# Sixteen steps of the last block joined to the second group, and two reordered endings

## What was changed

The last block's first 16 steps are no longer its own chunks. They are loaded and multiplied with the second group, as a fourth block of its first four chunks (1 MB each, 512 columns), and 12 chunks of three blocks follow. VectorE adds them into a fourth block of the sums; this is folded right after the fourth chunk, and after the second group two more matmuls add the block's share of the product with W and of the degree to last_ps. The last group keeps 48 steps in 14 chunks (it had 64 in 18). The places at which TensorE makes the neighbour part and the degrees of a group are kept, counted in chunks of the following group. In the endings of the first two groups relu and the squares move from ScalarE to VectorE, and the statistics go ahead of eps_m. In the last chain cross_terms goes ahead of the wait for norm_sq, own_var becomes a scalar_tensor_tensor, and the subtraction of the mean from y is an instruction of its own ahead of the wait for std.

```diff
--- before.py
+++ after.py
...
-GROUPS = (4, 3, 1)
-STEPS = ((4,) * 16, (4,) * 16, (2, 2) + (4,) * 14 + (2, 2))
-LAST = len(GROUPS) - 1
-BASE = [sum(GROUPS[:g]) for g in range(len(GROUPS))]
+SETS = (4, 3, 1)
+LAST = len(SETS) - 1
+START = [sum(SETS[:g]) for g in range(len(SETS))]
+JOINT_STEPS = 16
+JOINT_BLOCKS = SETS[1] + SETS[LAST]
+GROUPS = (SETS[0], JOINT_BLOCKS, SETS[1], SETS[LAST])
+BASE = (START[0], START[1], START[1], START[LAST])
+SET = (0, 1, 1, LAST)
+FROM = (0, 0, JOINT_STEPS, JOINT_STEPS)
+STEPS = ((4,) * 16, (4,) * 4, (4,) * 12, (2, 2) + (4,) * 10 + (2, 2))
...
+            number = sum(c.set == SET[g] for c in chunks)
+            chunks.append(Chunk(len(chunks), g, number, FROM[g] + sum(steps[:i]), s, at))
...
-HIDDEN_STEPS = ("DEG", "Z", "EPS_DEG", "M", "Y", "EPS_M", "STATS", "MOMENTS", "INV_STD", "SHIFT")
-
-
-LAST_STEPS = ("DEG", "Z", "EPS_DEG", "EPS_DEG_SQ", "NORM_SQ", "OWN_VAR", "MEAN_SHARE", "CROSS", "SQUARES", "M", "REST",
-              "MEAN", "Y", "INV_STD", "OUT")
+HIDDEN_STEPS = ("DEG", "Z", "NORM_SQ", "RELU", "EPS_DEG", "M", "Y", "STATS", "EPS_M", "MOMENTS", "INV_STD", "SHIFT")
+LAST_STEPS = ("DEG", "Z", "EPS_DEG", "EPS_DEG_SQ", "NORM_SQ", "CROSS", "OWN_VAR", "MEAN_SHARE", "SQUARES", "M", "REST",
+              "MEAN", "Y", "Y_CENTRED", "INV_STD", "OUT")
...
+        sums = [sb(f"sums{g}", [P, SUM_STEPS, n, P]) for g, n in enumerate((SETS[0], JOINT_BLOCKS))]
...
                 copy_hT(g)
-                make_relu(g)
-                act.wait_ge(relu_made, g + 1)
-                for k in own(g):
-                    last = nc.scalar.activation(square[:, k, :], relu[:, k, :], ACT.Square,
-                                                accum_out=norm_sq[:, k:k + 1])
-                last.then_inc(norm_sq_made, 1)
-                act.wait_ge(norm_sq_made, g + 1)
+                act.wait_ge(tail_step, step(g, "NORM_SQ"))
                 make_norm(g)
                 make_std(g)
...
+                part, blocks, half = sums[c.set], GROUPS[c.group], SUM_STEPS // 2
                 dve.wait_ge(chunk_landed[c.slot], c.landing)
-                src = ring[:, c.slot, 0:c.width]
+                src = ring[:, c.slot, 0:c.width].rearrange("p (s k n) -> p s k n", s=SUM_STEPS, n=P)
                 if c.number < 2:
-                    to = part[:, c.number * half:(c.number + 1) * half]
-                    nc.vector.tensor_tensor(to, src[:, 0:half], src[:, half:c.width], ALU.add).then_inc(chunk_summed, 1)
+                    to = part[:, c.number * half:(c.number + 1) * half, :, :]
+                    nc.vector.tensor_tensor(to, src[:, 0:half, :, :], src[:, half:, :, :],
+                                            ALU.add).then_inc(chunk_summed, 1)
                 else:
                     dve.wait_ge(chunk_summed, c.index)
-                    nc.vector.tensor_tensor(part[:, :], part[:, :], src, ALU.add).then_inc(chunk_summed, 1)
+                    to = part[:, :, 0:blocks, :]
+                    nc.vector.tensor_tensor(to, to, src, ALU.add).then_inc(chunk_summed, 1)
+            def fold(g, f, blocks):
+                steps = SUM_STEPS >> f + 1
+                to = sums[g][:, 0:steps, blocks, :]
+                return nc.vector.tensor_tensor(to, to, sums[g][:, steps:2 * steps, blocks, :], ALU.add)
             def fold_sums(g):
                 for f in range(FOLDS):
-                    width = (SUM_STEPS >> f + 1) * GROUPS[g] * P
                     if f == 0:
                         dve.wait_ge(chunk_summed, GROUP_END[g])
                     else:
                         dve.wait_ge(sums_folded, g * FOLDS + f)
-                    nc.vector.tensor_tensor(sums[g][:, 0:width], sums[g][:, 0:width], sums[g][:, width:2 * width],
-                                            ALU.add).then_inc(sums_folded, 1)
+                    fold(g, f, slice(0, SETS[g])).then_inc(sums_folded, 1)
+            def fold_joint():
+                for f in range(FOLDS):
+                    if f == 0:
+                        dve.wait_ge(chunk_summed, JOINT_END)
+                    else:
+                        dve.wait_ge(joint_folded, f)
+                    fold(1, f, slice(SETS[1], JOINT_BLOCKS)).then_inc(joint_folded, 1)
...
                 last.then_inc(tail_step, 1)
+                after(g, "Z")
+                for k in own(g):
+                    last = nc.vector.scalar_tensor_tensor(out=square[:, k, :], in0=z[:, k, :], scalar=0.0,
+                                                          in1=z[:, k, :], op0=ALU.max, op1=ALU.mult,
+                                                          accum_out=norm_sq[:, k:k + 1])
+                last.then_inc(tail_step, 1)
+                nc.vector.tensor_scalar(relu[:, cols(g), :], z[:, cols(g), :], 0.0, None,
+                                        ALU.max).then_inc(tail_step, 1)
                 nc.vector.tensor_scalar(eps_deg[:, cols(g)], deg[:, cols(g)], L2_EPS, None,
...
             def residual(g):
-                dve.wait_ge(relu_made, g + 1)
                 after(g, "M")
                 for k in own(g):
                     last = nc.vector.scalar_tensor_tensor(out=y[:, k, :], in0=x_sb[:, k, :], scalar=m[:, k:k + 1],
                                                           in1=relu[:, k, :], op0=ALU.mult, op1=ALU.add)
+                last.then_inc(tail_step, 1)
+            def take_stats(g):
+                after(g, "Y")
+                for k in own(g):
+                    last = nc.vector.bn_stats(stats[:, k, :], y[:, k, :])
                 last.then_inc(tail_step, 1)
                 nc.vector.scalar_tensor_tensor(out=eps_m[:, cols(g)], in0=m[:, cols(g)], scalar=LN_EPS,
                                                in1=m[:, cols(g)], op0=ALU.mult,
                                                op1=ALU.mult).then_inc(tail_step, 1)
-            def take_stats(g):
-                after(g, "Y")
-                for k in own(g):
-                    last = nc.vector.bn_stats(stats[:, k, :], y[:, k, :])
-                last.then_inc(tail_step, 1)
...
-                after(g, "NORM_SQ")
-                nc.vector.tensor_scalar(own_var[:, :], norm_sq[:, col], eps_deg_sq[:, :], x_var_eps[:, :], ALU.max,
-                                        ALU.mult).then_inc(tail_step, 1)
-                dve.wait_ge(relu_made, g + 1)
-                nc.vector.tensor_scalar(mean_share[:, :], relu_sum[:, :], -1.0 / D ** 2, None,
-                                        ALU.mult).then_inc(tail_step, 1)
                 nc.vector.scalar_tensor_tensor(out=cross_terms[:, :], in0=z[:, k, :], scalar=0.0, in1=x_scaled[:, :],
                                                op0=ALU.max, op1=ALU.mult,
                                                accum_out=cross[:, :]).then_inc(tail_step, 1)
+                after(g, "NORM_SQ")
+                nc.vector.scalar_tensor_tensor(out=own_var[:, :], in0=norm_sq[:, col], scalar=eps_deg_sq[:, :],
+                                               in1=x_var_eps[:, :], op0=ALU.max, op1=ALU.mult).then_inc(tail_step, 1)
+                dve.wait_ge(relu_made, 1)
+                nc.vector.tensor_scalar(mean_share[:, :], relu_sum[:, :], -1.0 / D ** 2, None,
+                                        ALU.mult).then_inc(tail_step, 1)
                 after(g, "OWN_VAR")
                 nc.vector.scalar_tensor_tensor(out=squares[:, :], in0=norm_sq[:, col], scalar=1.0 / D,
                                                in1=own_var[:, :], op0=ALU.mult, op1=ALU.add).then_inc(tail_step, 1)
@@ -463,10 +491,13 @@
                 after(g, "M")
                 nc.vector.scalar_tensor_tensor(out=y[:, k, :], in0=x_centred[:, :], scalar=m[:, col],
                                                in1=relu[:, k, :], op0=ALU.mult, op1=ALU.add).then_inc(tail_step, 1)
+                after(g, "Y")
+                nc.vector.tensor_scalar(y_centred[:, :], y[:, k, :], relu_mean[:, :], None,
+                                        ALU.subtract).then_inc(tail_step, 1)
...
                 after(g, "INV_STD")
-                nc.vector.tensor_scalar(out_sb[:, k, :], y[:, k, :], relu_mean[:, :], inv_std[:, col], ALU.subtract,
+                nc.vector.tensor_scalar(out_sb[:, k, :], y_centred[:, :], inv_std[:, col], None,
                                         ALU.mult).then_inc(tail_step, 1)
...
-                if c.number + 1 == len(STEPS[c.group]):
-                    fold_sums(c.group)
+                if c.index + 1 == JOINT_END:
+                    fold_joint()
+                if c.index + 1 == GROUP_END[c.set]:
+                    fold_sums(c.set)
                 at = c.number - ENDING_AT
-                if c.group and 0 <= at < len(ending):
-                    ending[at](c.group - 1)
+                if c.set and 0 <= at < len(ending):
+                    ending[at](c.set - 1)
...
+                if g == 1:
```

(95 more changed lines are left out.)

## The computation

```python
def _layernorm(x, axis=-1, eps=1e-05):
    m = jnp.mean(x, axis=axis, keepdims=True)
    v = jnp.var(x, axis=axis, keepdims=True)
    return (x - m) / jnp.sqrt(v + eps)

# X: (8192, 64) f32, adj: (8192, 8192) f32 of zeros and ones, W: (128, 64), b: (64,)
def _L0_gnn_ref(X, adj, W, b):
    deg = jnp.clip(jnp.sum(adj, axis=1, keepdims=True) + 1.0, 1.0, None)
    h_neigh = (adj @ X + X) / deg
    z = jnp.concatenate([X, h_neigh], axis=1) @ W + b
    out = jax.nn.relu(z)
    norm = jnp.linalg.norm(out, axis=1, keepdims=True)
    return out / jnp.maximum(norm, 1e-12)

x = _layernorm(x + _L0_gnn_ref(x, adj, W, b))
```

## The kernel as it stood

| | |
|---|---|
| median of 3 runs | 122.84 us (122.45 to 123.74) |
| profiled execution | 123.12 us |
| span of its slowest core | 121.5 us (cores 119.0 to 121.5) |
| PE / DVE / ACT busy | 72% / 61% / 18% |
| DMA | 36.10 MB, mean 297 GB/s |
| adj matmuls of groups 1 and 2 | 56.9 us busy, 256 records |
| adj matmuls of the last block | 10.7 us busy, 256 records |
| adding up chunks on VectorE | 56.7 + 4.3 us |

### Its profile

How to read it: one execution, slowest core, us unless ns; L and a number is a source line. 1 busy time by engine, 2 the same in 40 slices (tenths; PEclk the granted TensorE clock), 3 DMA queues, 4 the chain that set the end, 5 groups by cost and what they waited for, 6 DMA issues and landing times.

```text
span 121.5 us, 1928 instructions; the slowest of 8 cores (119.0 to 121.5 us)
## 1 busy us (share of the span) xinstructions
PE 87.7 (72%) x676; PEld 46.8 (39%) x676; DVE 74.1 (61%) x99; ACT 21.9 (18%) x60; POOL 1.0 (1%) x9
## 2 busy tenths in 40 slices
PE   0000297999999995999989999875585559964920
PEld 0000121546355441445535575322231127864910
DVE  3000222987777775876779697989796769036052
ACT  0002300031131111113111230130204001042311
POOL 3000000000000000000000000000000000000000
PEclk9999999999999999999999999999999999998695
DMA  3899999999999999999999999999999999993200
GB/s 86 301 320 294 318 326 335 321 348 324 359 326 335 348 337 321 340 324 364 326 351 334 336 358 320 353 334 355 342 283 332 322 299 359 324 312 119 86 3 11
DMA packets 7785, 36.10 MB, mean 297 GB/s; under 512 B 992, under 2 KB 1760, under 8 KB 5600
## 3 DMA queue, kind: packets, MB, share of 16 engines
q1 hardware_dynamic: 7632, 35.92, 88.3%
q10 hardware_dynamic: 144, 0.07, 0.5%
HBM read 35.72 MB, written 0.26 MB: 296 GB/s over the span
## 4 chain that ended last, share of the span: by engine, by line
DMA 52%; SPq 27%; PE 11%; issue 4%; DVE 4%; ACT 0%; DVEq 0%
DMA ring<-adj 52%; SPq L218 26%; PE last_ps L506 9%; DVE sums L330 2%; PE hT_ps L495 1%; PE zn_ps L574 1%; PE deg_ps L586 1%; ACT std L313 0%; SPq L211 0%; DVE out_sb L469 0%; DVE z L433 0%; DVE square L439 0%; DVE inv_std L467 0%; DVE m L456 0%; DVE deg L431 0%
## 5 line engine op out<-in xcount | busy, mean ns | idle before, releaser
L495 PE MATMUL hT_ps<-ring,x_sb 128*64 128x512 f32 (+1 forms) x256 | 56.9, 569 | 25.8 <-DMA ring<-adj 25.6
L330 DVE TENSOR_TENSOR sums<-sums,ring 128x2048 f32<-128x2048 f32 (+1 forms) x28 | 56.7, 2025 | 18.0 <-DMA ring<-adj 17.7
L495 PEld LDWEIGHTS hT_ps<-ring,x_sb 128*64 128x64 f32 x256 | 17.8, 140 | 51.9 <-issue 48.4
L326 DVE TENSOR_TENSOR sums<-ring 128x1024 f32<-128x1024 f32 (+1 forms) x4 | 4.3, 1089 | 14.4 <-DMA ring<-adj 14.4
L506 PE MATMUL last_ps<-xw,ring 128*64 128x65 f32 x256 | 10.7, 246 | 2.6 <-issue 2.5
L506 PEld LDWEIGHTS last_ps<-xw,ring 128*64 128x64 f32 x256 | 10.0, 160 | 3.5 <-issue 2.9
L539 PEld LDWEIGHTS z_self_ps<-w_neigh_pair,x_pairs 128*128 128x128 f32 x64 | 7.8, 191 | 4.7 <-issue 4.7
L539 PE MATMUL z_self_ps<-w_neigh_pair,x_pairs 128*128 128x128 f32 x64 | 9.1, 285 | 0.0
L265 ACT ACTIVATE xw<-z_self_ps 128x512 f32<-128x512 f32 x8 | 4.8, 598 | 20.4 <-PE z_self_ps L539 20.4
L262 ACT ACTIVATE x_pairs<-last_ps 128x512 f32<-128x512 f32 x8 | 4.8, 597 | 11.2 <-PE last_ps L524 11.2
L524 PEld LDWEIGHTS last_ps<-identity,x_sb 128*128 128x128 f32 x32 | 3.4, 141 | 6.3 <-issue 6.3
(11 more groups left out here) (62 smaller groups left out, 34.5 us busy)
## 6 DMA issues: line engine op xcount, KB each, us to landing
ring<-adj SPq DMA_DIRECT2D x16, 1024.0 KB, 32.5
ring<-adj SPq DMA_DIRECT2D x16, 768.0 KB, 28.3
ring<-adj SPq DMA_DIRECT2D x14, 256.0 KB, 13.1
x_sb<-x SPq DMA_DIRECT2D x1, 2048.0 KB, 10.0
ring<-adj SPq DMA_DIRECT2D x4, 128.0 KB, 16.0
out<-out_sb SPq DMA_DIRECT2D x1, 224.0 KB, 2.0
params_sb<-params ACTq DMA_DIRECT2D x1, 64.0 KB, 10.2
out<-out_sb SPq DMA_DIRECT2D x1, 32.0 KB, 1.5
```

Of the source, the lines that this page charges most:

```text
L326: nc.vector.tensor_tensor(to, src[:, 0:half], src[:, half:c.width], ALU.add).then_inc(chunk_summed, 1)
L330: nc.vector.tensor_tensor(part[:, :], part[:, :], src, ALU.add).then_inc(chunk_summed, 1)
L495: last = nc.tensor.matmul(hT_ps[g][half * D:(half + 1) * D, 0:c.cols], x_sb[:, j, :], ring[:, c.slot, s * c.cols:(s + 1) * c.cols], start= ...
```

## Expected

Bound by adj's arrival until about 108 us, then by what follows the big chunks. 122.84 + 2.3 (later last chain) - 0.2 (its new order) is 124.9 us; with the pause partly elsewhere on some cores 124.4, range 121.2 to 125.9.

## Measured

Slower: a run takes 0.7% more time than it did.

| | before | after |
|---|---|---|
| median of all runs, us | 123.34 (121.81 to 124.73, 22 runs) | 123.88 (122.48 to 124.70, 22 runs) |
| ratio to before | | 1.007, 95% interval 1.0038 to 1.0102 |
| profiled execution, us | 123.12 | 123.48 |
| span of the slowest core, us | 121.5 | 121.9 |
| median of the eight spans, us | 119.3 | 121.65 |

The change makes the kernel a little slower. The ratio is one of undisturbed runs alone; as the kernel before spreads more widely, that takes out more of its upper half, and the medians of all runs lie nearer together (1.004 here). In the two profiled executions the slowest core lost 0.4 us and the median core 2.35 us.

The account below looks back on a forecast made before the run.

Parts of the forecast that it names:

- the second group's ending starts late and pushes the last chain: Second group's degrees fall at or behind TensorE's pause; its ending starts at 113.1 instead of 106.28 us, last chain 2.3 later.
- the last steps and the pause are the same bytes at the same place in the stream, nothing comes off that tail: TensorE's last block: the 113 records behind the 2.50 us pause stay after the change, so nothing comes off their 5.21 us.
- The savings: Second group's ending: relu and squares on VectorE save 0.6 us, statistics order 0.1; last chain's new order saves 0.2.
- The rival on the other side: Pause not tied to stream place, degrees by 109 us, ending hidden, fewer steps left: 121.3 us; faster by over 1% got 0.22.

## Review

### Why the prediction was right in its range and wrong in two of its steps

**The main cause.** Sixteen steps of the last block now come ahead of the second group's end, and that end moves back with them. VectorE began to fold the second group's sums at 102.0 us before and at 105.6 us after (medians of eight cores); the sixteen steps are 1 MiB, which at the 341 GB/s of the stream is 3.1 us of that. The second group's ending (degree, norm, layer norm) hangs on this: its first step on VectorE moved from 106.4 to 110.2 us, its last ended at 115.9 instead of 112.4. Before, it had ended 1.3 to 3.9 us ahead of the last chain on every core, and TensorE set the start of the last chain (the last block's own ending). Now it ends about when TensorE ends, and on five of eight cores the last chain waits for it. With 30 matmuls of the first group left out, which takes away a pause of TensorE, the last chain started within 0.02 us of the ending on all eight cores; with the degrees then made three chunks earlier, the median time fell by 1.4 us, from 123.15 to 121.72. With the sixteen steps put back into the last group, and the new endings kept, the last chain started at 113.1 to 115.4 us again, the median of the eight spans was 118.6 us over all executions (119.0 before on the same chip, 121.1 changed), and the ratio of the times was 1.002 (0.996 to 1.008), an interval that doesn't shut out 1.007 by itself.

**Why 0.7% and not more.** The median of the eight spans grew by 2.35 us and the slowest one by 0.4. Before the change cores 0 and 4 ended 2.2 us behind the median: they came out of their pause at 110.9 us and went through the 113 records behind it mostly at a granted clock of 0.50 (5.19 us, where core 7 needed 3.62; core 5 needed 5.19 too, but went on 2.2 us earlier). After it only 54 records were left behind the pause, 2.70 us on the slowest core, at 0.50 again. So the slowest core went on 3.4 us later, had 2.5 us less behind its pause and a last chain 0.5 us shorter, which leaves 0.4 us. The median core started its last chain 2.5 us later and was through it 0.2 us faster.

The forecast was 124.4 us, from 121.2 to 125.9, against the measured 123.88: slower was the right side, but 0.7% lies within 1%, to which I gave 0.3, and not beyond it, to which I gave 0.48. That the number came so near is in part luck: I started from 122.84 us, the median of three, and 22 gave 123.34. The loss that I forecast was 1.6 us; 0.5 was measured by the medians, 0.9 by the ratio.

**The step "the second group's ending starts late and pushes the last chain": right, its size too large.** I let the degrees fall behind the pause, at 113.1 us. They came ahead of it, at 109.6 to 111.0. That term was 3.8 us and not 6.8. The last chain of the slowest core so started 0.9 us later, at 117.07, and not 2.3, and there it was TensorE that it waited for; on core 6, with the same span, it was the ending.

**The step "the last steps and the pause are the same bytes at the same place in the stream, nothing comes off that tail": wrong.** The tail behind the pause was 5.2 us on the slowest core and became 2.7. The pause goes by TensorE's instructions, not by adj. It came behind record 563 of 676 before and behind record 562 of 616 after; 36 idle records at the head of the program moved it by 35; with 60 records left out it was gone. In each case where it stood, a 16 KB packet on an instruction queue had begun 2.2 to 2.9 us ahead of the resumption, on every core that paused in six traces. On two cores of the kernel with the degrees made earlier the packet had begun 2.8 and 3.2 us before TensorE came to the place, and there it ran through. The Trainium skill, Runtime: NRT & Kernel Launch, section Instruction fetch mechanics, says that an engine's instructions are refilled in blocks of 16 KiB or 256 instructions by a DMA queue of its own while the current block runs, the cost mostly hidden. With that, as an estimate, five blocks are 1280 instructions, and the 562 matmul records and 562 weight loads ahead of the pause leave 156 for waits and the like, of which the trace shows 86. The packets' size agrees with the rule; that the cost is hidden does not hold here: TensorE stood for 0.3 to 3.5 us, until at least 2.2 us behind the packet's start. What the request waited for isn't seen in the trace; that it stood behind adj's packets is likely and was only argued.

So, with the place of the pause fixed in the program, the shift of work ahead of it made it later by 3.4 us on the slowest cores, and left half as many records behind it. Both hardly show in the sum, as they cancel in part.

**The savings.** I gave the ending 0.7 us for squares on VectorE and the new order. With the new endings alone it took 5.34 us from its first step to the end of shift, its last on VectorE, where it had taken 6.04: 0.7. In the changed kernel it was 5.71, since some 0.4 us of idle time without a releaser lies ahead of its statistics; with the new endings alone that gap isn't there. For the last chain I had said 0.2 us; it went from 3.41 to 2.94 us where TensorE ended last (0.33 us of that is a gap without a releaser that was there before and is gone), and to 3.23 on core 6, where relu had to wait for ScalarE's output. That wait, put at up to 0.6, was 0.3.

**The rival on the other side** (degrees made by 109 us, fewer steps behind the pause, 121.3 us) had both its parts half right: the degrees came at 110.2 and the tail was shorter. It took the kernel with a shorter instruction stream and earlier degrees to come near, at 121.72 us where the kernel before took 122.67.

**What stays open.** Even with neither pause nor late degrees the kernel was level with the one before (ratio 1.001, 0.997 to 1.006; 0.992 by the medians), and I had expected a gain of 0.7% at least. On six of eight cores the ending was still the limit, so more may lie in a shorter ending or another split; that wasn't tried. How much of the time the pause alone costs isn't settled, as the kernels with and without it were not timed side by side.

### What to carry to other kernels

Moving work of the last stage into an earlier one moves the end of the earlier stage back, and with it all that hangs on that end: before it is done, add the moved bytes' time to the chain that starts there and see how far it stood from the last chain, on the median core as well as on the slowest. A pause that no semaphore explains is to be counted in instructions: if two kernels pause behind the same record, and not at the end of a chunk, look for an instruction packet in the DMA view. And a slowest core that stands 2 us behind the others can hide a loss of all of them.

### What the runs showed of the hardware

- 36 matmul records and as many weight loads without use, at the head of the program, where TensorE waits for data anyway, went with a ratio of 1.019 (1.012 to 1.026) to the kernel before, where the change without them had 1.007 in another series: they moved the pause to where 89 records were left instead of 54.
- The packet of instructions began 2.3 to 2.9 us before TensorE went on, in the traces before and after and on all cores that paused. The next one on that queue followed 3.6 to 4.5 us behind it.
- VectorE has such gaps as well. In the last chain before the change, 0.33 us without a releaser stand ahead of the square; after it there is none there, and 0.41 us ahead of the second group's statistics. The chains of waits of core 0 before and core 6 after:

```profile
116.89 0.33 issue
117.22 0.24 DVE square L439 x2
...
113.39 0.69 DVE y L408 x3
...
114.12 0.41 issue
114.53 0.48 DVE stats L415 x3
```

Each is followed within 2 us by a packet on the other instruction queue (q14), at 117.9 and 115.2 us. That these belong together is argued from the order of times alone.
